# A two-layer graph kernel: every engine's steps in another order, and the second layer's copy moved from ScalarE to VectorE

## The edit

- `run_groups` takes the number of lags for each engine: SyncE 0, TensorE 2, VectorE 3, GpSimd 3, ScalarE 4 (before, 3 on all). Every engine has a new order within the turn, and many steps have another lag.
- ScalarE's copy of the second layer, `keep_y`, is gone. VectorE writes z instead, in `scale_y`, as the bank times rstd, after the deviation is there.
- The one-hot sit no longer carries rstd: one comparison of 128x512 with broadcast operands takes the place of four of 128x128 with a multiplication.

```diff
+        def upto(g, n):
+            return min(g + n, groups) if isinstance(g, int) else g + n
+
+        def run_groups(eng, body, lags):
             def turn(t):
-                body(*(t - lag if 0 <= t - lag < groups else None for lag in range(4)))
-            for t in range(4):
+                body(*(t - lag if 0 <= t - lag < groups else None for lag in range(lags + 1)))
+            for t in range(lags + 1):
                 turn(t)
...
-            def keep_y(g, k):
-                q, s = TILES * g + k, slot(k)
-                act.wait_ge(sem["e_yps"], q + 1)
-                if reuse(g, k) is not None:
-
-                    act.wait_ge(sem["e_ops"], GB * g if k == 0 else GB * g + k - 2)
-                fn(z[:, s, :], y_ps, ACT.Copy).then_inc(sem["e_z"], 1)
...
+            def scale_y(g, k):
+                q, s = TILES * g + k, slot(k)
+                dve.wait_ge(sem["e_rstd"], q + 1)
+                if reuse(g, k) is not None:
+                    dve.wait_ge(sem["e_ops"], GB * g if k == 0 else GB * g + k - 1 - (0, 2, 2, 2, 2)[k] + 1)
+                tt(z[:, s, :].rearrange("p (c n) -> p c n", c=CH), y_ps.rearrange("p (c n) -> p c n", c=CH),
+                   rstd[:, s, :].unsqueeze(2).to_broadcast([128, CH, 128]), ALU.mult).then_inc(sem["e_z"], 1)
+
             def row_hot_t(g, k):
                 q, s = TILES * g + k, slot(k)
-                dve.wait_ge(sem["e_rstd"], q + 1)
                 dve.wait_ge(sem["e_ies"], q + 1)
...
-                for n in range(CH):
-                    last = ts(sit[:, s, cut(n)], iota_i1, ies[:, s, n:n + 1], rstd[:, s, n:n + 1],
-                              ALU.is_equal, ALU.mult)
-                last.then_inc(sem["e_sit"], 1)
+                tt(sit[:, s, :].rearrange("p (c n) -> p c n", c=CH), iota_i1.unsqueeze(1).to_broadcast([128, CH, 128]),
+                   ies[:, s, :].unsqueeze(2).to_broadcast([128, CH, 128]), ALU.is_equal).then_inc(sem["e_sit"], 1)
```

More of the change, by code:

```diff
@@ L262, in two_graph_layers @@
         block = ctx.enter_context(nc.Block())
-        def run_groups(eng, body):
+        def upto(g, n):
+            return min(g + n, groups) if isinstance(g, int) else g + n
+        def run_groups(eng, body, lags):
             def turn(t):
-                body(*(t - lag if 0 <= t - lag < groups else None for lag in range(4)))
-            for t in range(4):
+                body(*(t - lag if 0 <= t - lag < groups else None for lag in range(lags + 1)))
+            for t in range(lags + 1):
                 turn(t)
-            with eng.Fori(1, groups - 3) as g:
-                body(g + 3, g + 2, g + 1, g)
-            for t in range(groups, groups + 3):
+            with eng.Fori(1, groups - lags) as g:
+                body(*(g + lags - lag if lag < lags else g for lag in range(lags + 1)))
+            for t in range(groups, groups + lags):
                 turn(t)
@@ L517, in finish_3, with body @@
                 tt(fin1[:, :], fin1[:, :], grp(x1_all, g), ALU.add).then_inc(sem["fin3"], 1)
-            def body(a, b, e, f):
+            def body(a, b, c, d):
+                if c is not None:
+                    h_part(c)
+                if b is not None:
+                    keep_x2(b)
+                    badness(b)
+                    hold(b)
+                    weights_1(b)
+                if d is not None:
+                    finish_1(d)
+                if b is not None:
+                    weights_2(b)
+                    weights_3(b)
+                    weights_4(b)
                 if a is not None:
                     cast_adj(a)
+                if d is not None:
+                    finish_2(d)
+                    finish_3(d)
+                if a is not None:
                     cols_1(a)
@@ L756, in store, with body @@
                 act.dma_start(grp(out, g), fo[:, :]).then_inc(sem["stored"], 16)
-            def body(a, b, e, f):
+            def body(a, b, c, d, e):
+                if d is not None:
+                    squares(d, 2)
+                if b is not None:
+                    l0_bc(b)
+                if d is not None:
+                    inv_std(d, 2)
+                    relu(d, 3)
+                if b is not None:
+                    l0_lse(b)
+                if c is not None:
+                    distance(c, 0)
+                if b is not None:
+                    l0_logs(b)
+                if d is not None:
+                    squares(d, 3)
+                if c is not None:
+                    l0_rs(c)
+                if d is not None:
+                    inv_std(d, 3)
+                    relu(d, 4)
+                if b is not None:
+                    l0_lnd(b)
+                if d is not None:
+                    squares(d, 4)
+                if c is not None:
+                    l0_x1t(c)
+                if b is not None:
+                    l0_u(b)
+                if e is not None:
+                    store(e)
+                if b is not None:
+                    l0_w0(b)
+                if d is not None:
+                    inv_std(d, 4)
+                if b is not None:
+                    l0_at2(b)
+                if c is not None:
+                    keep_x1(c)
+                if b is not None:
+                    l0_at(b)
+                if c is not None:
+                    split0(c, 0)
+                    distance(c, 1)
+                    split0(c, 1)
                 if a is not None:
-                    l0_x(a)
                     l0_sqx(a)
-                if e is not None:
-                    relu(e, 0)
+                if c is not None:
+                    split1(c, 0)
+                    split1(c, 1)
                 if a is not None:
                     l0_norm(a)
-                if e is not None:
-                    distance(e, 2)
+                if c is not None:
+                    distance(c, 2)
                 if a is not None:
@@ L772, in body @@
                     l0_m(b)
+                if c is not None:
+                    relu(c, 0)
+                    distance(c, 3)
+                if b is not None:
                     l0_sqm(b)
[L774 to L779, removed]
+                if c is not None:
+                    squares(c, 0)
+                    inv_std(c, 0)
+                    relu(c, 1)
@@ L780, in body @@
+                if a is not None:
+                    l0_x(a)
+                if d is not None:
+                    finish(d)
+                if c is not None:
+                    distance(c, 4)
+                    squares(c, 1)
                 if a is not None:
                     l0_rows(a)
[L782 to L786, removed]
                 if b is not None:
@@ L788, in body @@
                     l0_un(b)
-                if e is not None:
-                    relu(e, 2)
+                if c is not None:
+                    inv_std(c, 1)
                 if b is not None:
                     l0_ez(b)
[L794 to L799, removed]
+                if c is not None:
+                    relu(c, 2)
@@ L800, in body @@
                 if a is not None:
                     l0_esig(a)
[L802 to L805, removed]
                 if b is not None:
[L807 to L833, removed]
@@ L851, in body @@
[L851 to L855, removed]
+                    bad(b)
+            run_groups(act, body, 4)
             act.wait_ge(sem["stored"], 16 * groups)
@@ L1186, in finish_b, with body @@
                 last.then_inc(sem["fout"], 1)
-            def body(a, b, e, f):
+            def body(a, b, c, d):
+                if b is not None:
+                    denominator(b)
+                if d is not None:
+                    scale_y(d, 3)
+                if c is not None:
+                    norm0_b(c)
+                if d is not None:
+                    gamma_out(d, 1)
+                if b is not None:
+                    pairs_b(b)
+                if c is not None:
+                    row_hot(c, 0)
+                if b is not None:
+                    exponent(b)
+                if d is not None:
+                    row_hot_t(d, 3)
+                if b is not None:
+                    clip_u(b)
+                if d is not None:
+                    row_hot_t(d, 4)
+                    scale_y(d, 4)
+                if c is not None:
+                    col_hot(c, 0)
+                if d is not None:
+                    gamma_out(d, 2)
+                if c is not None:
+                    split_r1(c, 0)
+                    row_hot(c, 1)
+                    split_r1(c, 1)
+                if a is not None:
+                    x_sq(a)
+                if c is not None:
+                    split_t2(c, 0)
+                    split_t2(c, 1)
+                if a is not None:
+                    reciprocals(a)
+                if d is not None:
+                    gamma_out(d, 3)
+                if c is not None:
```

(164 more changed lines are left out.)

62 lines of the change are left out of this document (7 added, 55 removed).

## The computation

```python
# layer 0: hyperbolic attention over the edges
x_t = logmap0(x, C)
left = x_t @ att_w[:D]; right = x_t @ att_w[D:]
att = jax.nn.sigmoid(left[:, :, None] + right[:, None, :] + att_b) * adj
x_local = logmap(x[:, :, None, :], x[:, None, :, :], C)
support_t = jnp.einsum('bij,bijd->bid', att, x_local)
x = _layernorm(x + expmap(x, support_t, C))
# layer 1: a two-layer network on every edge, normalised, summed over the row
hi = jnp.einsum('bsh,hk->bsk', x, W1[:H])
hj = jnp.einsum('bsh,hk->bsk', x, W1[H:])
h = jax.nn.relu(hi[:, :, None, :] + hj[:, None, :, :] + b1)
y = jnp.einsum('bijk,kl->bijl', h, W2) + b2
y = _layernorm(y, gamma, beta)
x = _layernorm(x + jnp.einsum('bij,bijh->bih', adj, y))
```

## The kernel as it stood

| | |
|---|---|
| time, median of 3 | 782.68 us (780.81 to 782.81) |
| the profiled execution | 780.99 us, span 778.9 us |
| granted TensorE clock, mean | 0.843 of full speed |
| VectorE (DVE) busy | 594.0 us, 76% |
| TensorE (PE) busy | 566.5 us, 73% |
| ScalarE (ACT) busy | 480.5 us, 62% |
| GpSimd (POOL) busy | 358.2 us, 46% |
| chain that ended last | DVE 32%, PE 31%, ACT 13%, issue 12%, POOL 8% |

### Profiler output for the unedited kernel

The page is one execution under the profiler, slowest core; times in us unless marked ns, Lnnn a source line. Parts: engine busy times, 40 slices in busy tenths (PEclk is TensorE's granted clock), DMA queues, the critical chain, the costliest instruction groups (busy, mean ns, idle before and its releaser), DMA issues.

```text
span 778.9 us, 15970 instructions
## 1 busy us (share of the span) xinstructions
PE 566.5 (73%) x3589; PEld 424.7 (55%) x3636; DVE 594.0 (76%) x1898; ACT 480.5 (62%) x1605; POOL 358.2 (46%) x932
## 2 busy tenths in 40 slices
PE   1356868686777868677786867878686787867884
PEld 1245555565656556465655646565564656555653
DVE  3457787879787787978879797887979788795863
ACT  2335767666676766667676666767566676755752
POOL 1473635364643536464353645435364553534221
PEclk9999988878797887879788787978878797887996
DMA  4102010101001010100101010020101002000000
GB/s 118 54 1 68 5 65 1 69 15 55 28 18 63 0 67 13 54 27 15 66 0 67 13 54 27 9 72 0 67 13 54 27 6 75 0 27 0 29 1 29
DMA packets 15355, 26.72 MB, mean 34 GB/s; under 512 B 2096, under 2 KB 2864, under 8 KB 15328
## 3 DMA queue, kind: packets, MB, share of 16 engines
q1 hardware_dynamic: 10720, 18.03, 7.5%
q10 hardware_dynamic: 4608, 8.39, 2.8%
HBM read 18.02 MB, written 4.19 MB: 29 GB/s over the span
## 4 chain that ended last, share of the span: by engine, by line
DVE 32%; PE 31%; ACT 13%; issue 12%; POOL 8%; DVEq 1%; POOLq 1%; DMA 1%; SPq 1%; ACTq 0%; another core or an unknown queue 0%
PE bank L1498 7%; DVE sit L1154 5%; DVE si L1126 4%; PE bank L1510 4%; PE bank L1485 3%; PE bank L1441 3%; PE bank L1486 3%; ACT ht L718 3%; ACT sq L736 2%; DVE den L973 2%; PE bank L1411 2%; DVE x1s L1071 2%; DVE hh L1047 2%; PE bank L1496 2%; POOL dl L376 2%
## 5 line engine op out<-in xcount | busy, mean ns | idle before, releaser
L1485 PE MATMUL bank<-si,tb 128*128 128x128 bf16 (+1 forms) x367 | 103.2, 329 | 17.8 <-DVE tb L1115 16.7
L1154 DVE TENSOR_SCALAR sit<-ch,ies,rstd 128x128 f32<-128x128 f16 x320 | 89.9, 345 | 33.4 <-ACT rstd L746 33.0
L1498 PE MATMUL bank<-w2c,ht 128*128 128x128 f32 x640 | 110.8, 326 | 0.0
L1486 PE MATMUL bank<-sj,tb 128*128 128x128 bf16 (+1 forms) x370 | 103.3, 326 | 3.5 <-DVE sj L1136 2.2
L1498 PEld LDWEIGHTS bank<-w2c,ht 128*128 128x128 f32 x640 | 93.3, 224 | 21.1 <-issue 21.1
L736 ACT ACTIVATE sq<-bank 128x128 f32<-128x128 f32 x320 | 83.3, 280 | 1.3 <-PE bank L1498 1.2
L1510 PE MATMUL bank<-z,sit 128*128 128x128 f32 x512 | 80.6, 310 | 0.0
L371 POOL TENSOR_TENSOR w<-w,adjt 128x512 f32<-128x512 f32 x16 | 20.3, 1269 | 129.3 <-issue 129.3
L718 ACT ACTIVATE ht<-bank,b1c 128x512 f32<-128x512 f32 x80 | 54.9, 687 | 34.7 <-PE bank L1486 34.1
L726 ACT ACTIVATE z<-bank 128x512 f32<-128x512 f32 x80 | 47.7, 596 | 46.2 <-PE bank L1498 46.2
L1510 PEld LDWEIGHTS bank<-z,sit 128*128 128x128 f32 x512 | 75.4, 226 | 0.0
(11 more groups left out here) (216 smaller groups left out, 1514.2 us busy)
## 6 DMA issues: line engine op xcount, KB each, us to landing
adjs<-adj_n SPq DMA_DIRECT2D x16, 256.0 KB, 2.7
xts<-x_t SPq DMA_DIRECT2D x16, 256.0 KB, 2.9
x_all<-x_n SPq DMA_DIRECT2D x16, 256.0 KB, 3.4
adjt<-adj_t SPq DMA_DIRECT2D x16, 256.0 KB, 2.7
x_all<-x1s ACTq DMA_DIRECT2D x16, 256.0 KB, 2.3
out<-fo ACTq DMA_DIRECT2D x16, 256.0 KB, 2.1
ch<-c_fp SPq DMA_DIRECT2D x1, 448.2 KB, 4.4
cf<-c_f SPq DMA_DIRECT2D x1, 192.0 KB, 2.4
```

What stands on the lines that cost most here:

```text
L1154: last = ts(sit[:, s, cut(n)], iota_i1, ies[:, s, n:n + 1], rstd[:, s, n:n + 1], ALU.is_equal, ALU.mult)
L1485: mm(h_ps[:, cols_], tb[:, u, n, 0:128], si[:, s, cols_], start=(n == 0), stop=False)
L1486: last = mm(h_ps[:, cols_], tb[:, u, n, 128:256], sj[:, s, cols_], start=False, stop=(n == PARTS - 1))
L1498: last = mm(y_ps[:, cut(n)], ht[:, cut(n)], w2c[:, :], start=False, stop=(n == CH - 1))
```

## Timing with the edit

New time over old: 0.861, so faster.

| | time, median | ratio to before (95% interval) |
|---|---|---|
| before | 782.74 us | |
| after | 673.21 us (671.89 to 677.17) | 0.861 (0.856 to 0.865) |

A forecast was written before the change was run, and what follows sets the result against it. The prediction took the order of steps hopping between engines, not any engine's load, as the bound: 782.7 us less 50 us of TensorE waits, VectorE's extra 19 us hidden, gives 733 us, range 697 to 778 us.

The forecast's parts named there:

- No engine fills the turn, so the order bounds it: Steady-state turn of 45.2 us: VectorE is busy 37.1 us, TensorE 35.4 us per group, so step order sets the time.
- The two exchanged steps cost VectorE 19 us: One-hot and scaled copy on VectorE: 1.36 instead of 1.12 us a tile, 19 us more on 80 tiles.
- It hides in idle time: VectorE's added 19 us was to fit in its idle time and add nothing to the kernel's time.
- ScalarE's 3.0 us a turn matter only where its queue delays the relu: ScalarE loses 47.7 us of copying, 3.0 us a turn, claimed to count only where its queue holds up the relu.
- Half of TensorE's 101.0 us of waits close, 50 us: TensorE's waits for VectorE's normalised rows (50.6 us) and ScalarE's relu (50.4 us): half to close, saving 50 us.
- VectorE's floor leaves at most 6.9 us a turn: VectorE needs about 38.3 us of the 45.2 us turn, so at most 6.9 us a turn can be gained.
- The bank is held until VectorE's pass, 810 us: Second layer's bank frees later; half of 0.68 us in series on 80 tiles, no wait closes: 810 us; slower 0.16.

## Looking back

### Why the prediction had the sign right and the size wrong

**The main cause.** What sets a turn is a loop of dependent steps through layer 0 and the queues of four engines: the small columns (128x4, one number per node), hh (the rows before they are normalised), the normalised rows, then the tables made of them and the next group's weights, that group's weighted sums, and its columns again. The new order and the exchange (VectorE's scaled copy and single comparison for ScalarE's copy and four comparisons) shortened this loop from 45.5 to 38.3 us; 16 turns of 7.2 us are 115 us, against 109.5 us measured (782.7 to 673.2 us). That it is the loop, and not an engine's load, is shown by work put on and off it. In the new kernel, 27 us of VectorE time put on the loop (GpSimd's two passes for a flag moved beside the normalised rows, which stretched them) cost 36.6 us, and the gather of tile 0 (24 small matmuls on TensorE) moved ahead of the weighted sums, with no work added, cost 25 us. Work put back mostly off the loop cost little: 38 us more on VectorE (four comparisons for one) 7.7 us, and ScalarE's copy put back as dead work, 0.60 us in each of 80 tiles, 2.2 us, which is within the intervals. In the old kernel, moving four comparisons, stretched to 3.04 us beside GpSimd, off the loop gained 16 us, and moving them to another place on it lost 6 us.

**Step by step.**

- *"No engine fills the turn, so the order bounds it."* Right. VectorE, the busiest, was busy 594.0 of 778.9 us, and with the new order but without the exchange the kernel took 727.2 us (about 55 us less).
- *"The two exchanged steps cost VectorE 19 us."* Right: 54.8 + 55.1 - 89.9 = 20.0 us. *"It hides in idle time"* held in the new order: four comparisons instead of one, 38 us more for VectorE, cost 7.7 us.
- *"ScalarE's 3.0 us a turn matter only where its queue delays the relu."* Right as far as it was tried: with ScalarE's copy put back as dead work of the same length, in the new order, the kernel took 675.4 us, the same as without it within the intervals.
- *"Half of TensorE's 101.0 us of waits close, 50 us."* This is the step that failed, in kind and not only in size. The two waits closed by 20.8 us and the kernel gained 109.5 us. A wait of TensorE is where the loop passes TensorE; the loop also stands in VectorE's and GpSimd's queues, where nobody is idle and no wait shows. In the old kernel hh had its input at 410.77 us and began at 412.93, behind four comparisons that GpSimd stretched to 3.04 us; that is 2 us of each turn with VectorE busy. Between the rows and the sums the old kernel's loop ran over GpSimd's weights, which came 11.6 us behind the rows and 7.9 us after the change; TensorE's own wait for them was only 17.0 us in the whole execution, and the forecast had no term for it. The gather ahead of the sums is a further step of this kind, shown in the new kernel alone (25 us).
- *"VectorE's floor leaves at most 6.9 us a turn."* The measured 7.2 us went past it. The floor was worked out from busy times as they stood, and part of that busy time was VectorE standing beside GpSimd: with the order moved, those comparisons fell from 757 to 250 ns and the table split from 1318 to 684 ns, and VectorE is busy 33.8 us for each group after the change (541.5/16), with 20 us more work in all. A floor from stretched durations is no floor.
- *"The bank is held until VectorE's pass, 810 us."* It has that sign in the old order only: the exchange alone took 791.7 us, 9 us more, and whether the held bank or VectorE's 20 us did that was not separated. In the new order the exchange took about 54 us off (727.2 to 673.2 us). By the trace, 2.65 us of the 3.45 us a turn come from one place: with the old one-hot, tile 2's waits 0.64 us for the inverse deviation right ahead of hh, then runs beside GpSimd for 3.59 us; the one-hot that does not carry it ends within 0.1 us of the start of GpSimd's pass there. With four comparisons that do not carry it, that piece of the loop stays short (4.84 us against 7.33 us), so what counts is that the one-hot waits no more, not that it is a single instruction.

**What stays open.** Of the 7.2 us a turn, 1.8 lie between the columns and hh, 3.8 between the normalised rows and the sums, 1.3 between the sums' reductions and the next columns, 0.3 in the reductions. The gather's place (25 us in the new kernel, where the tables' bank holds the sums) and the comparisons' place (16 us in the old kernel) were tried alone; the rest of the moves, the lags and GpSimd's order were not, and so no run shows which move brought the weights forward. TensorE's granted clock rose from 0.843 to 0.930 of full speed, and its busy time fell by 54.8 us for the same matmuls. On the loop, turning the rows fell from 1.11 to 0.93 us and the sums from 1.46 to 1.15 us in the mean, 0.5 us a turn, so an estimate of 8 us for these two steps; what the clock gave elsewhere was not separated.

### What to carry to other kernels

In a kernel where several groups are in flight and no engine is full, follow one value around until it meets itself a turn later, and add up that loop from the timelines, queue time included. Here it, and not the sum of the waits or of the busy times, gave the size of the gain. Look for the branch that arrives last in each kernel, for it can change with the order. Before moving a step or shortening it, ask whether it stands ahead of a step of the loop on its own engine; here 38 us mostly off the loop cost 8 us, and 27 us on it cost 36.6 us. And where an instruction takes some times its shortest duration, look at what the neighbour runs at that moment before counting the time as that engine's work.

### What the runs showed of the hardware

Many of VectorE's instructions on SBUF stretched while GpSimd made its passes, even the smallest: the first Newton step on 128x4, 152 ns at its shortest in the kernel after, had a median of 1222 ns in the kernel before, where it met GpSimd's q2e, and four comparisons of 128x128 took 3.04 instead of 0.74 us beside three passes. It went both ways: GpSimd's product w, 1269 ns at its shortest, had a median of 1875 ns in the kernel after, where VectorE's one-hot ran into it. The scaled copy z, which reads a PSUM bank and a small column, stayed at 677 to 693 ns in all 80 places, at 353.08 us with GpSimd's tx beginning at the same time. The Trainium skill, page "SBUF — State Buffer", section "Who interferes with whom", says that the two engines lock a shared pair of ports, that whoever issues first keeps it for the whole instruction, and that a VectorE instruction with at most one SBUF input outside the two-port modes does not contend. The durations here agree with the first and the last. Who issues first the records do not settle: w is recorded as starting 0.06 us ahead of the one-hot (366.30 and 366.36 us), and yet w stretched and the one-hot took its usual 0.69 us. So the same product can be cheap or dear by the operands it is given, and by what stands beside it.

The granted clock, in the one turn of the traces from columns to columns, was 0.95 of full speed after; in the turn from 418.85 to 464.02 us of the kernel before it was 0.80. The levels are 1.2 and 2.4 GHz. In the old kernel's turn the granted clock was 0.50 (the lower level) while the rows were turned at 421.74 us, after TensorE had stood still for 3.30 us, and the four matmuls took 1.12 us; it was 0.50 again from 432.5 to 442 us, after a stretch in which TensorE was busy 4.4 of 6 us. In the new kernel's turn the rows were turned at 363.08 us, after 1.83 us of standing still, at 1.00 and in 0.65 us, and the clock was 0.50 from 365 to 368 us only, after TensorE had been busy 0.65 us of the 3 us before.
